# Weights split one chain ahead, and VectorE work of a tile's end moved between the blocks of the next chain

**Profile.** The page is one execution under the profiler, slowest core; times in us unless marked ns, Lnnn a source line. Parts: engine busy times, 40 slices in busy tenths (PEclk is TensorE's granted clock), DMA queues, the critical chain, the costliest instruction groups (busy, mean ns, idle before and its releaser), DMA issues.

```text
span 1944.5 us, 17718 instructions; the slowest of 8 cores (1935.1 to 1944.5 us)
## 1 busy us (share of the span) xinstructions
PE 1466.3 (75%) x7000; PEld 712.9 (37%) x7000; DVE 777.3 (40%) x1137; ACT 254.8 (13%) x295; POOL 33.2 (2%) x36
## 2 busy tenths in 40 slices
PE   0999888886788898888774239792979297939884
PEld 0444577763343444444321014331433043403331
DVE  3333222235443333333423961366235713482253
ACT  3101000000000000000011012211222023112311
POOL 0212000000000000000000000000000000000000
PEclk9999899998998999999887569895989599969987
DMA  6322100000000000000000023221322132313321
GB/s 196 92 80 61 33 23 23 23 1 1 1 1 0 1 0 1 1 0 1 1 0 0 1 60 92 65 65 65 98 71 70 54 88 75 87 43 87 87 65 43
DMA packets 127890, 85.36 MB, mean 44 GB/s; under 512 B 2624, under 2 KB 117440, under 8 KB 127808
## 3 DMA queue, kind: packets, MB, share of 16 engines
q1 hardware_dynamic: 121216, 67.45, 12.3%
q0 software_dynamic: 2432, 8.39, 1.3%
q10 hardware_dynamic: 4160, 8.39, 1.2%
HBM read 71.64 MB, written 12.58 MB: 43 GB/s over the span
## 4 chain that ended last, share of the span: by engine, by line
PE 71%; DVE 19%; ACT 4%; DMA 3%; issue 2%; DVEq 0%; SPq 0%; ACTq 0%
PE psAB L733 27%; PE psV L433 11%; PE psAB L351 10%; PE psAB L313 9%; PE psAB L269 9%; PE psT L549 2%; DMA X0F<-x 2%; DMA WQ<-wvp 1%; ACT PS L384 1%; DVE T L850 1%; DVE T L657 1%; DVE T L673 1%; DVE TB L666 1%; DVE TB L773 1%; DVE TB L682 1%
## 5 line engine op out<-in xcount | busy, mean ns | idle before, releaser
L733 PE MATMUL psAB<-TB,WFQB 128*128 128x512 bf16 x2304 | 521.3, 390 | 196.6 <-DVE WFQB L711 196.6
L733 PEld LDWEIGHTS psAB<-TB,WFQB 128*128 128x128 bf16 x2304 | 229.9, 100 | 492.3 <-issue 235.8
L711 DVE SCALAR_TENSOR_TENSOR WFQB<-WFQB,WFQE 128x1024 bf16<-128x1024 bf16 x96 | 116.4, 1223 | 258.4 <-ACT WFQB L707 256.9
L313 PE MATMUL psAB<-WQ,X0H 128*128 128x256 bf16 x1024 | 178.8, 283 | 26.9 <-DMA WQ<-wvp 26.9
L433 PE MATMUL psV<-VH,PT 128*128 128x512 bf16 x544 | 177.9, 426 | 25.7 <-DVE PT L418 25.7
L269 PE MATMUL psAB<-X0H,WQ 128*128 128x512 bf16 x512 | 154.6, 384 | 45.7 <-DVE WQ L247 45.7
L313 PE MATMUL psAB<-WQ,X0L 128*128 128x256 bf16 x512 | 144.8, 283 | 0.0
L707 ACT CAST WFQB<-WFQE 128x1024 bf16<-128x1024 f32 x96 | 98.8, 1040 | 254.0 <-PE psAB L733 140.7
L351 PE MATMUL psAB<-KH,X0H 128*128 128x512 bf16 x320 | 121.3, 379 | 0.0
L351 PE MATMUL psAB<-KL,X0H 128*128 128x512 bf16 x320 | 121.3, 379 | 0.0
L351 PE MATMUL psAB<-KH,X0L 128*128 128x512 bf16 x320 | 121.3, 379 | 0.0
(11 more groups left out here) (131 smaller groups left out, 1179.6 us busy)
## 6 DMA issues: line engine op xcount, KB each, us to landing
WFQE<-wtr SPq DMA_DIRECT2D x32, 512.0 KB, 3.7
WFQE<-wtk SPq DMA_DIRECT2D x32, 512.0 KB, 3.7
WFQE<-wtv SPq DMA_DIRECT2D x32, 512.0 KB, 3.7
X0F<-x SPq DMA_DIRECT2D x4, 2048.0 KB, 12.7
y<-T ACTq DMA_DIRECT2D x4, 2048.0 KB, 6.9
WQE<-wat SPq DMA_DIRECT2D x8, 512.0 KB, 4.9
FSW<-wat POOLq DMA_DIRECT2D x8, 512.0 KB, 4.5
WQ<-wvp SPq DMA_DIRECT2D x8, 512.0 KB, 5.4
```

Source lines behind the costliest of these rows:

```text
L313: t.matmul(psAB.ap()[:, bank * 512: bank * 512 + 256], xw[:, cc, 1 + tc * 128: 1 + (tc + 1) * 128], WQ16[:, cc * 2 + wr, :], start=first, ...
L711: "vector", lambda v, s=s, h=h: v.scalar_tensor_tensor(WFQB4[:, :, s, 128:256], WFQB4[:, :, s, 0:128], -1.0, WFQE3[h][:, :, :], op0=ALU.mu ...
L733: t.matmul(psAB.ap()[:, bank * 512:(bank + 1) * 512], WFQB4[:, cc, s, wrow * 128:(wrow + 1) * 128], TB3[rhs_tb][:, cc, xofs: xofs + 512], ...
```

**Old kernel.**

| | before |
|---|---|
| time, median of 2 runs (lowest to highest) | 2036.28 us (1946.32 to 2126.23) |
| the profiled execution: time | 1946.3 us |
| its span, slowest core (all cores) | 1944.5 us (1935.1 to 1944.5) |
| mean granted TensorE clock, die 0, die 1 | 0.879, 0.879 |
| PE busy | 1466.3 us (75%) |
| DVE busy | 777.3 us (40%) |
| ACT busy | 254.8 us (13%) |

**Reference program.**

```python
# layer 0: causal attention, then a channel mix; each followed by a layer norm
x = _layernorm(x + _L0_attn_ref(x, L0_attn_W), axis=-1)
# the channel mix, per sequence (2048 tokens, C = 1024):
x_prev = jnp.concatenate([jnp.zeros((B, 1, C), x.dtype), x[:, :-1, :]], axis=1)
xr = mu_r * x + (1.0 - mu_r) * x_prev
xk = mu_k * x + (1.0 - mu_k) * x_prev
r = jax.nn.sigmoid(jnp.einsum('btc,dc->btd', xr, W_r))
k = jnp.einsum('btc,dc->btd', xk, W_k)
k_act = jnp.square(jax.nn.relu(k))
out = r * jnp.einsum('btc,dc->btd', k_act, W_v)
x = _layernorm(x + out, axis=-1)
```

**Patch.** During the blocks 6 and 7 of each chain, the first two weight blocks of the next chain are split, and the chain then skips its own splits of them. Between two tiles, xk of the next tile, the scaling and shifting of the output and its store are no longer written in a row: they go into a list (`drip`), and up to three entries of it are written after each block of the next chain, which is r. The output is written over the tile's x in X1F instead of T1, and ev_r no longer waits for the store. The last tile keeps its order.

```diff
+    drip = []
...
-            wfq_split(name, 0, tt)
+            if ("wfl", name, 0, tt) not in M:
+                wfq_split(name, 0, tt)
...
                 wfqb_free[s] = M[("mm", name, dck, tt)]
-                if dck + 1 < NCH:
+                if dck + 1 < NCH and ("wfl", name, dck + 1, tt) not in M:
                     wfq_split(name, dck + 1, tt)
                 if dck + 2 < NCH:
                     wfq_load(name, wi, dck + 2, tt)
                 if nxt is not None and dck in (5, 6):
                     wfq_load(nxt[0], nxt[1], dck - 5, nxt[2])
+                if nxt is not None and dck in (6, 7):
+                    wfq_split(nxt[0], dck - 6, nxt[2])
                 evac_fn(dck)
+                for _ in range(3):
+                    if drip:
+                        drip.pop(0)()
 
         def ev_r(dc, tt=tt):
             W("scalar", M[("mm", "r", dc, tt)])
-            W("scalar", ("dmo", 16 * tt))
...
         W("tensor", M[("x2p", tt)])
         if tt > 0:
-            W("tensor", M[("l2v", tt - 1)])
+            W("tensor", M[("y", tt - 1)])
...
-        W("vector", M[("l2bc", tt)])
-        guard("vector", lambda v: v.tensor_copy(B2B.ap(), psT.ap()), "dve")
-        for cc in range(NCH):
+        def y_b2b(tt=tt):
+            W("vector", M[("l2bc", tt)])
+            if ("d", tt + 1) in M:
+                W("vector", M[("d", tt + 1)])
+            guard("vector", lambda v: v.tensor_copy(B2B.ap(), psT.ap()), "dve")
+
+        def y_cc(cc, tt=tt, ts=ts):
             tb = psE.ap() if cc % 2 == 0 else psV.ap()[:, 0:512]
             guard("vector", lambda v, cc=cc, tb=tb: v.tensor_tensor(
                 tb, T3[0][:, cc, :], psV.ap()[:, 512:1024], op=ALU.mult), "dve")
-            b = (lambda v, cc=cc, tb=tb: v.tensor_tensor(
-                T3[1][:, cc, :], tb, B2B.ap(), op=ALU.add))
+            b = (lambda v, cc=cc, tb=tb, ts=ts: v.tensor_tensor(
+                X1F3[:, cc, 1 + ts: 513 + ts], tb, B2B.ap(), op=ALU.add))
...
+        def y_out(tt=tt, ts=ts):
+            W("scalar", M[("y", tt)])
+            W("scalar", ("dmo", cnt["dmo"]))
+            M[("yout", tt)] = I("scalar", lambda sc, ts=ts: sc.dma_start(
+                out=y_3[:, :, ts: ts + 512], in_=X1F3[:, :, 1 + ts: 513 + ts]), "dmo")
+
+        def tail_piece(k, u=tt + 1):
...
         if tt + 1 < NTT:
-            emit_prep_tail(tt + 1)
+            for _k in range(NCH + 2):
+                drip.append(lambda _k=_k: tail_piece(_k))
+            drip.append(y_b2b)
+            for _cc in range(NCH):
+                drip.append(lambda _cc=_cc: y_cc(_cc))
+            drip.append(y_out)
+        else:
+            y_b2b()
+            for _cc in range(NCH):
+                y_cc(_cc)
+            y_out()
```

More of the change, by code:

```diff
@@ L855, in build_program @@
                 O("vector", b)
[L857 to L860, removed]
-        if tt + 1 < NTT:
-            emit_prep_tail(tt + 1)
+        def y_out(tt=tt, ts=ts):
[4 more added lines that the diff above has]
+        def tail_piece(k, u=tt + 1):
+            ts2 = u * 512
+            if k == 0:
+                W("vector", M[("xr", u)])
+            if k < NCH:
+                b = (lambda v, cc=k, ts2=ts2: v.scalar_tensor_tensor(
+                    T3[5][:, cc, :], T3[2][:, cc, :], MUK.ap()[:, cc:cc + 1],
+                    X1F3[:, cc, ts2: 512 + ts2], op0=ALU.mult, op1=ALU.add))
+                if k == NCH - 1:
+                    guard("vector", b, "dve")
+                else:
+                    O("vector", b)
+            elif k == NCH:
+                guard("vector", lambda v: v.tensor_copy(
+                    TB3[4][:, :, 0:512], T3[5][:, :, :]), "dve")
+            else:
+                M[("xk", u)] = guard("vector", lambda v: v.scalar_tensor_tensor(
+                    TB3[4][:, :, 512:1024], TB3[4][:, :, 0:512],
+                    -1.0, T3[5][:, :, :], op0=ALU.mult, op1=ALU.add), "dve")
+        if tt + 1 < NTT:
+            for _k in range(NCH + 2):
[4 more added lines that the diff above has]
+            drip.append(y_out)
+        else:
+            y_b2b()
+            for _cc in range(NCH):
+                y_cc(_cc)
+            y_out()
     ops["sync"].append(("w", "dmo", cnt["dmo"]))
```

**Estimate beforehand.** In the last stage TensorE was taken to set the pace inside the chains and VectorE between tiles. Savings of 70 us at boundaries and 13 us at pauses, less 4 us for clock: 1946.3 - 83 + 4 = 1867 us, range 1852 to 1888.

**Outcome.** Change in run time: -4.4%.

| | before | after |
|---|---|---|
| time, median of all runs (lowest to highest) | 1946.95 us (1944.99 to 2188.59), 10 runs | 1934.41 us (1857.19 to 2108.28), 11 runs |
| the profiled execution: time | 1946.3 us | 1861.0 us |
| its span, slowest core (all cores) | 1944.5 us (1935.1 to 1944.5) | 1859.4 us (1851.6 to 1859.4) |
| PE busy | 1466.3 us (75%) | 1466.6 us (79%) |
| DVE busy | 777.3 us (40%) | 776.9 us (42%) |

The time ratio is 0.9559, with a 95% interval of 0.9544 to 0.9574. In many runs one die had a lower clock and took some per cent longer, which is why the medians of all runs hardly differ; the ratio leaves those runs out, and the experiments are compared by the last stage. The last stage is counted here from a core's first matmul of the r, k and v chains to the end of that core's span.

A forecast was written before the change was run, and what follows sets the result against it.

The forecast's parts named there:

- 23.2 us saved at each of the three boundaries: Between tiles, v to the next r: 54.76 - 28.90 - 2.62 = 23.2 us saved each time, 70 us in all.
- the pauses between r and k: Between the r and k chains of all four tiles: a pause of 3.19 us goes in each, 13 us saved.
- r would start where the broadcasts end: At each tile boundary: the wait before r ends with the layer norm's broadcast matmuls, 28.90 us, before the added term.
- the second early split: At the end of v: it stands before the last block's evacuation and adds about 2.62 us to each boundary.
- a lower clock in the unbroken stretch of r and k: In the k chains: without a pause the full clock may be lost, 41.61 us becoming about 43.60, some 4 us in all.
- nothing between k and v: Between the k and v chains: squaring and splitting of k stay, so no saving was expected.
- The danger that was named: Inside r: portions delay the splits; TensorE waiting 2 us in each of 21 blocks would shrink the gain to about 1910 us.

**Why the prediction was right.**

The forecast was 1867 us, with a range of 1852 to 1888; the profiled execution took 1861.0 us, and the ratio to the kernel before is 0.9559 (0.9544 to 0.9574). The prediction had the mechanism right: 23.2 us saved at each of the three boundaries between tiles (from the end of the v chain to the start of the next r chain), against 23.7 measured, and the pauses between r and k gone.

**The main cause.** The kernel became faster because TensorE no longer waits between two tiles for VectorE to finish the old tile's output and the next tile's xk, which r does not read. The time from the end of v to the start of r fell from 54.86 to 31.16 us. At three boundaries that is 71.1 us of the 87.9 us that the last stage lost (796.6 to 708.7 us), with the busy time of VectorE unchanged (777.3 and 776.9 us). The change has two halves: the next chain's first weights are split early, and VectorE's output and xk work is written in portions between the blocks of r. Both attack this one wait. The last stage took 796.5 us before and 708.5 us after (medians of the cores). With the early split alone it took 750.3 us, with the work in portions alone 725.0 us; the two savings, 46.2 and 71.5 us, add up to 117.7 us, 29.7 us more than the 88.0 us that both brought together.

**Why it takes both place and spreading.** With the early split alone r began as early as after the change, and then stood still for 13.60 us before its third block, whose split waited behind the row of VectorE work. In that kernel r's evacuations also waited for the store of the output, and by the trace that wait ended only 2 us earlier, so this run alone does not single out VectorE's order. The kernel without that wait does: with the work moved behind r's first block, but in one portion, TensorE waited 13.4, 11.7 and 10.8 us there (core 1). Of these, by the trace, 3.8, 1.8 and 1.8 us are due to the store that stood ahead of a weight cast on ScalarE, and 9 to 10 us each to VectorE's work. The Trainium skill, Perfetto Trace Analysis, section Optimization Strategy, says that where the most-contended engine changes over time, interleaving the regimes can help. The trace agrees: to spread VectorE's regime through TensorE's chain, and not to do it in one row behind r's first block, was worth 38.4 us (746.9 to 708.5).

**The start of r.** The prediction said that r would start where the broadcasts end, 28.90 us after the v chain, and that the second early split would add 2.62 us before the last evacuation of v. Both held, the second a little smaller. With the early splits for r left out, and those for k and v kept, the boundary was 28.89 us; so the term is 2.27 us. The early split for r gained nothing, because r's first split hides behind the broadcasts anyway: that kernel's last stage took 698.7 us, 9.8 us less than after the change.

**Between r and k.** Four pauses, 13.06 us in all, were expected to go and went. With the portions alone, and so with the pauses kept, the cost was larger than the pauses: 365.16 us for r, pause and k, against 345.79 us. After the pause k began at a mean clock of 0.86 and took 43.15 us in tile 1, where the kernel before, with the same pause, had a k chain of 41.61 us at 1.00. In tile 0 both kernels had 44.5 us, at 0.93. Why the clock fell in some cases and not in the other is open.

**What was mis-sized.** The prediction charged about 4 us for a lower clock in the unbroken stretch of r and k: 41.61 us for k were to become 43.60. In four tiles these figures make 8 us, so the term was also added up wrong. No such loss came: the k half ran at 1.00 in all four tiles. The prediction had carried the mean clock of another stage (0.93, with other matmuls) over to this one. That the chains came out even in the sum (345.76 us before without the pauses, 345.79 us after) is a balance that it did not foresee: 3.1 us won in tile 0, whose k had run at 0.93 after its pause, and about as much lost in the other three, most of it in short stops. It also expected nothing between k and v; the early split took 0.46 us off each pause, 1.8 us. The v chains were 1.9 us shorter in all, for which no cause was shown. All misses went the same way, and the predicted net of 79 us became 87.9 us in the stage. The slowest core's span fell by less, 85.1 us, because in that execution it entered the stage 2.8 us later (1150.71 against 1147.87).

**The danger that was named.** The portions could have delayed the splits inside r and made TensorE wait 2 us in each of 21 blocks. Something of that kind is there, but small: one stop of 0.8 us in each r chain of the tiles 1 to 3. VectorE's timeline after the change, around the sixth block of r, and the two matmul groups of TensorE there (start us, us, engine, line, operation, out<-in, idle before and releaser):

```profile
1343.86 4.42 DVE L889 SCALAR_TENSOR_TENSOR TB<-TB,T 128x4096 bf16<-128x4096 bf16 x1
1348.45 0.69 DVE L854 COPY B2B<-psT 128x512 f32<-128x512 f32 x1 [0.17 <-DVE TB L889]
1349.24 0.70 DVE L858 TENSOR_TENSOR psE<-T,psV 128x512 f32<-128x512 f32 x1
1350.04 0.69 DVE L860 TENSOR_TENSOR X1F<-psE,B2B 128x512 f32<-128x512 f32 x1
1350.65 1.22 DVE L712 SCALAR_TENSOR_TENSOR WFQB<-WFQB,WFQE 128x1024 bf16<-128x1024 bf16 x1
```

```profile
1323.36 27.98 PE L735 MATMUL psAB<-TB,WFQB 128*128 128x512 bf16 x120
1352.12 8.08 PE L735 MATMUL psAB<-TB,WFQB 128*128 128x512 bf16 x36 [0.79 <-ACT T L759]
```

TensorE pauses once, 0.8 us, in the r chain of this tile. The trace names an evacuation on ScalarE (L759) as the releaser, but by the program this block waits for no evacuation so late; it waits for the split that ends at 1351.87. That split stood behind the three entries that begin at 1343.86 and end at 1350.73, the longest of them 4.42 us. That reading is argued from the program and the two timelines, and no run isolated it. The Trainium skill, Perfetto Trace Analysis, section Optimizing Scalar/DVE Operations, advises to break up instructions of an engine that isn't saturated but causes bubbles on others; the trace is in line with it (one 4.42 us instruction, 0.8 us of bubble), and no run here broke it up.

**What to carry to other kernels.**

Where an engine works in program order, look for work that the next critical step doesn't read but that stands ahead of it in the list, and write it in portions between the steps of the next long stretch of the other engine; moving it behind the first block without spreading it gave back 38.4 of the 88.0 us here (a last stage of 746.9 us against 708.5). When two edits attack the same wait, time each alone: their savings overlap, and a piece of one (the early split for r: the stage was 9.8 us shorter without it, 6.8 us of that at the boundaries) can cost time once the other is in. An early preparation that waits for the last step of a chain holds up that step's evacuation when it stands in front of it, here by 2.27 us at each boundary; putting it behind the evacuation suggests itself, but no run did that.

**What the runs showed of the hardware that was not expected.**

A pause of 3.2 us in TensorE was followed by k chains of three speeds: 41.61 us at a mean granted clock of 1.00 (the kernel before, tiles 1 to 3), 43.15 to 43.30 us at 0.96 (the work in portions without the early split, tiles 1 to 3; in tile 1 the first 11 us at 0.86), and 44.5 us at 0.93 (tile 0 of both). The two levels are 1.2 and 2.4 GHz, and a mean between them says that part of the stretch ran at the lower one. So such a pause can cost more than its length: in tile 0, r and k took 89.06 us not counting the pause, and 85.94 us in one piece, so another 3.1 us went with it.

With all twenty portions behind r's first block, the issue of the 2 MB store held ScalarE's sequencer for 2.22 us at the first boundary (2.22 to 2.50 us over the eight cores) and for 0.38 us at the other two. On every core one packet of the instruction queue (q14 in the profile) moved in the 4.3 us around the start of the long issue, and none around the short ones; that loading of instructions made it long is a reading that no run tested. Either way a store's issue on a compute engine is work in that engine's list, and here the cast behind it released the matmuls.
